# Masked graph attention on eight cores: three score banks, zero-tile products in the load phase, another order of projections and tail, one burst per attention product

## The chip, the cores and the metric

The kernel runs on the 8 cores of one Trainium2 chip. Each core works alone on two of the sixteen graphs; all hold all four weights. The metric is the device time of the slowest core in microseconds, as a median of several runs. Nothing is exchanged between cores.

## What is computed

```
x = layernorm(x + gnn(x, adj, Wq, Wk, Wv, Wo))         # x: 16 graphs x 512 nodes x 256, adj: 16 x 512 x 512

def gnn(x, adj, Wq, Wk, Wv, Wo):                        # 8 heads of 32
    q, k, v = heads(x @ Wq), heads(x @ Wk), heads(x @ Wv)
    scores = einsum('bhnd,bhmd->bhnm', q, k) / sqrt(32)
    attn = softmax(where(adj, scores, -inf), axis=-1)
    out = einsum('bhnm,bhmd->bhnd', attn, v)            # back to nodes x 256
    return relu(out) @ Wo
```

## The kernel before

**Steps.** A core has 2 graphs, 8 heads and 4 tiles of 128 nodes, so 64 pairs of head and tile: STEPS = 32 for a graph, in two groups of four heads (16 steps each). Here they are numbered 0 to 63 over both graphs; `s` in the code is the number within a graph `b`. For each step:

- `scores` (L278 on): one TensorE product of 128 x 512 from `stacks`, three stacked parts of Q and K, into a bank of `sc_ps`. The first four steps have no stack yet and take three products from `qk_parts`.
- `mask_and_min` (L681): VectorE adds the mask and finds the row minimum, from `sc_ps` into `probs`. This is called the masked tile.
- `exp` (L576): ScalarE's exponential in place, with the row sum into `den`.
- `turn` (L300): TensorE transposes the tile in four 128 x 128 products into a bank of `tr_ps` (two banks). This is called a turn.
- `copy_turned`: `tr_ps` into `probs_t`, on ScalarE for even steps (L586), on VectorE for odd ones (L696).

TensorE issues the score of step s + 3 (AHEAD = 3) just ahead of turn s. `sc_ps` has two banks, so that score waits for the masked tile of step s + 1. A turn waits for its exponential and for the copy of the turn two before it. On VectorE the masked tile of an even step s is followed by the copy of turn s - 3, on ScalarE the exponential of an even step s by the copy of turn s - 2.

**Work between the steps.** Everything else is written by hand between the steps, with `if s == n` in the queue of each engine. Each engine runs its queue in order, so a wait holds all that is behind it. On TensorE these are the projections of Q and K (`project_qk`, in two halves `c` of the 256 inputs) and of V (`project_v`), each cut into pieces of six or three products, which are called pieces; `spread_rden` (L344, 32 small products that bring the inverted row sums to the layout of the output); `attend` (L353), the attention-times-V product of a group, in two halves of 16 products, called the attention product; and `project_out_whole`. A projection of Q or K leaves a bank in two passes: ScalarE writes a rounded high part (`high_qk`, L599), then VectorE the rest, the low part (`low_qk`, L706), which counts `s_qklo` up. The low parts of graph 0 are 1 to 4 of that semaphore, those of graph 1 are 5 to 8. When a low part is there its bank is free and, once both parts of Q and K are there, the SP queue sends the stacks (`stack`, L233).

**Banks of PSUM.** Eight: two of `sc_ps`, two of `tr_ps`, two of `av_ps` (one for each group's attention product), two of `work_ps` for all projections and spreads.

**The start.** Weights and x land from 3.7 us on, in the order in which SP issues them. TensorE first does eight products of zero tiles (`warm`, L427), then the first projections (L317 to L321, each half of x as soon as it is cast): Q and K of group 0, Q of group 1, two scores, K of group 1, two scores, turn 0. ScalarE casts the two halves of x (`high_x`, L591), VectorE computes what the cast left (`low_x`, L701).

**The tail.** The last group of graph 1 is done in three parts of tiles (PARTS): `spread_part` (L391), `attend_part` (L376), `relu_part`; then the output projection of a tile (`project_out_tile`): three products of group 0 of the heads, its base (L419), and one of the last group (L421), which waits for the relu of its part. Tile 3 adds x with an identity product (L417) in TensorE. VectorE takes the statistics of a tile (L774) and normalises it (L788), GpSimd computes the inverse root, SP stores the tile.

## Time and profile before

| | us |
|---|---|
| median of three runs | 112.83 (112.53 to 113.15) |
| the profiled execution | 113.01 |
| its span on core 6, the slowest | 110.8 |
| spans of cores 0 to 7 | 109.6, 108.4, 108.8, 110.1, 109.6, 109.3, 110.8, 108.1 |
| busy on core 6: TensorE, VectorE, ScalarE, GpSimd | 101.2, 82.9, 75.1, 30.7 |

The span is the time from the first to the last instruction of the core's program; 2.2 us of the profiled execution lie around it. A timeline row gives start, duration, engine, line, operation, what is written and read, and in brackets the idle time ahead of it with what ended it. Transposes and products overlap, so the start of one to the start of the next tells more than their durations. The granted clock of TensorE is a share of 2.4 GHz.

### The profile page before, as it was taken

What the parts mean: (1) busy time and instruction counts of PE and PEld (TensorE: products, weight loads), DVE (VectorE), ACT (ScalarE), POOL (GpSimd) and SP (SyncE); (2) the same over time, 40 slices, a digit from 0 to 9 for tenths busy, and PEclk for the clock granted to TensorE, in tenths of its full rate; (3) what the DMA queues carried; (4) which work ended last, traced back from release to release, by engine and by line L of the source; (5) the groups of instructions that cost most, each with busy time, mean ns of one, the idle gap of its engine ahead of it and who ended that gap; (6) DMA issues with size and microseconds to landing.
All of it is one profiled execution on the core that took longest, in us unless ns stands there. A gap on an engine that the chain in (4) does not pass through costs nothing.

```text
span 110.8 us, 2337 instructions; the slowest of 8 cores (108.1 to 110.8 us)
## 1 busy us (share of the span) xinstructions
PE 101.2 (91%) x798; PEld 71.4 (64%) x798; DVE 82.9 (75%) x220; ACT 75.1 (68%) x182; POOL 30.7 (28%) x36
## 2 busy tenths in 40 slices
PE   5949999999999999999998999989999999989920
PEld 2325766799788876539995384759965486657810
DVE  0415579997979996468999671998999779576862
ACT  4223246899999899377999966689967868590000
POOL 2000460199000072405185000060000006992420
PEclk9996799999999999999999999999999999999995
DMA  3579478994899389400058820000005000003222
GB/s 61 136 234 328 177 187 202 259 216 116 198 235 327 93 203 206 104 4 0 0 121 203 201 48 0 3 0 6 0 0 189 6 3 0 0 0 126 70 95 95
DMA packets 9082, 12.33 MB, mean 111 GB/s; under 512 B 1072, under 2 KB 4656, under 8 KB 9072
## 3 DMA queue, kind: packets, MB, share of 16 engines
q1 hardware_dynamic: 9072, 12.19, 41.5%
q8 instruction: 6, 0.10, 0.5%
q14 instruction: 4, 0.03, 0.1%
HBM read 5.24 MB, written 1.05 MB: 57 GB/s over the span
## 4 chain that ended last, share of the span: by engine, by line
PE 59%; DVE 9%; issue 6%; ACT 5%; DVEq 1%; POOLq 1%; POOL 1%
PE tr_ps L300 18%; PE sc_ps L291 11%; PE av_ps L353 10%; PE work_ps L331 5%; PE work_ps L306 5%; DVE probs L681 3%; ACT probs L576 3%; PE av_ps L376 3%; PE work_ps L399 3%; DVE probs_t L696 2%; ACT probs_t L586 2%; PE work_ps L344 2%; DVE relu_t L731 1%; PE av_ps L344 1%; DVE row_min L681 1%
## 5 line engine op out<-in xcount | busy, mean ns | idle before, releaser
L576 ACT ACTIVATE probs<-probs,row_min 128x512 f32<-128x512 f32 x64 | 46.3, 725 | 12.0 <-DVE row_min L681 11.8
L681 DVE CUSTOM_DVE_ANT_0 probs<-sc_ps,mask 128x512 f32<-128x512 f32 x64 | 43.3, 684 | 13.8 <-PE sc_ps L291 11.5
L300 PE MATMUL tr_ps<-ident,probs 128*128 128x128 f32 x256 | 39.2, 275 | 1.5 <-DVE probs_t L696 0.4
L300 PEld LDWEIGHTS tr_ps<-ident,probs 128*128 128x128 f32 x256 | 30.9, 140 | 9.3 <-DVE probs_t L696 3.4
L291 PE MATMUL sc_ps<-stacks 96*128 96x512 f32 x60 | 27.5, 459 | 0.6 <-DVE row_min L681 0.5
L696 DVE COPY probs_t<-tr_ps 128x512 f32<-128x512 f32 x32 | 22.0, 686 | 0.0
L586 ACT COPY probs_t<-tr_ps 128x512 f32<-128x512 f32 x32 | 18.4, 575 | 4.0 <-PE tr_ps L300 3.4
L291 PEld LDWEIGHTS sc_ps<-stacks 96*128 96x128 f32 x60 | 11.3, 188 | 8.5 <-issue 4.8
L902 POOL TENSOR_SCALAR mask<-adj_in 128x512 bf16<-128x512 int32 x4 | 7.7, 1930 | 22.4 <-DVE row_min L681 22.4
L576 ACT ACTIVATION_READ_ACCUMULATOR probs<-probs,row_min 128x1 f32 x64 | 12.2, 191 | 0.0
L353 PE MATMUL av_ps<-probs_t,v_sb 128*32 128x512 f32 x96 | 11.5, 595 | 0.0
L917 POOL CAST xt_hi<-relu_t 128x512 fp32r<-128x512 f32 x3 | 1.8, 612 | 30.5 <-DVE relu_t L731 30.4
L599 ACT CAST qk_parts<-work_ps 128x512 fp32r<-128x512 f32 x6 | 3.5, 586 | 2.8 <-PE work_ps L321 2.3
L353 PEld LDWEIGHTS av_ps<-probs_t,v_sb 128*32 128x32 f32 x96 | 2.7, 109 | 4.1 <-issue 4.1
L681 DVE DVE_READ_ACCUMULATOR2_ANT row_min<- 128x1 f32 x64 | 5.3, 83 | 0.0
L331 PE MATMUL work_ps<-w_hi,xt_hi 128*128 128x256 f32 x16 | 5.2, 323 | 0.0
L706 DVE TENSOR_TENSOR qk_parts<-work_ps,qk_parts 128x512 fp32r<-128x512 f32 x6 | 4.1, 687 | 1.4 <-ACT qk_parts L599 1.4
L947 POOL TENSOR_SCALAR w_in<-v_sb,mean_var,rstd 128x256 f32<-128x256 f32 x4 | 4.9, 1226 | 0.2 <-POOL rstd L944 0.2
L892 POOL CAST w_hi<-w_in 128x512 fp32r<-128x512 f32 (+1 forms) x3 | 1.6, 542 | 11.4 <-DMA w_in<-in_L_gnn_Wk 10.1
L427 PE MATMUL sc_ps<-warm 128*128 128x512 bf16 x8 | 3.6, 631 | 1.2 <-DVE warm L803 1.2
L331 PE MATMUL work_ps<-w_lo,xt_hi 128*128 128x256 f32 x16 | 4.5, 281 | 0.0
L331 PE MATMUL work_ps<-w_hi,xt_lo 128*128 128x256 f32 x16 | 4.5, 281 | 0.0
(119 smaller groups left out, 130.4 us busy)
## 6 DMA issues: line engine op xcount, KB each, us to landing
stacks<-qk_parts SPq DMA_DIRECT2D x45, 128.0 KB, 2.4
xt_in<-in_x_t SPq DMA_DIRECT2D x4, 256.0 KB, 3.0
adj_in<-in_adj SPq DMA_DIRECT2D x4, 256.0 KB, 8.0
x_res<-in_x SPq DMA_DIRECT2D x2, 512.0 KB, 4.0
adj_in<-in_adj SPq DMA_DIRECT2D x1, 1024.0 KB, 7.9
out<-w_in SPq DMA_DIRECT2D x1, 512.0 KB, 3.8
out<-adj_in SPq DMA_DIRECT2D x4, 128.0 KB, 1.7
w_in<-in_L_gnn_Wq SPq DMA_DIRECT2D x2, 128.0 KB, 4.8
```

What stands on the lines that cost most here:

```text
L291: pe.matmul(sc_ps[:, s % 2, :], stacks[:, 0, HG * g + h, cols(t)], stacks[:, 1, HG * g + h, :], start=True, stop=True).then_inc(s_scored, 1)
L300: last = pe.transpose(tr_ps[:, s % 2, cols(m)], probs[:, s % SLOTS, cols(m)], ident[:])
L306: last = pe.matmul(dst, wp[:, which, c, cols(g)], xp[:, b, c, :], start=(c == 0 and n == 0), stop=(c == DT - 1 and n == 2))
L331: last = pe.matmul(work_ps[:, bank, i * D:(i + 1) * D], xp[:, b, c, cols(t)], wp[:, 2, c, :], start=(n == 0), stop=(n == 3 * DT - 1))
L353: last = pe.matmul(av_ps[h * DK:(h + 1) * DK, g, :], v_sb[:, b, m, c0:c0 + DK], probs_t[g][:, h, m, :], start=(m == 0), stop=(m == NT - 1))
L576: act.activation(probs[:, s % SLOTS, :], probs[:, s % SLOTS, :], ACT.Exp, bias=row_min[:, s:s + 1], scale=-1.0, accum_out=den[:, g, HG * t ...
L586: act.copy(probs_t[g][:, h, :, cols(t)], tr_ps[:, s % 2, :].rearrange("p (m n) -> p m n", m=NT)).then_inc(s_copied_a, 1)
L681: start_met(dve.tensor_tensor_reduce(probs[:, s % SLOTS, :], sc_ps[:, s % 2, :], mask[:, t, :], 1.0, 3.0e38, ALU.add, ALU.min, row_min[:, ...
L696: dve.tensor_copy(probs_t[g][:, h, :, cols(t)], tr_ps[:, s % 2, :].rearrange("p (m n) -> p m n", m=NT)).then_inc(s_copied_v, 1)
L706: dve.tensor_tensor(qk_parts[:, g, LOW[which], :], src, qk_parts[:, g, HIGH[which], :].bitcast(F32), ALU.subtract).then_inc(s_qklo, 1)
L902: start_met(pool.tensor_scalar(mask[:, t, :], adj_in[:, t, :], 0.0, NEG_EDGE, ALU.is_equal, ALU.mult)).then_inc(s_mask, 1)
L947: start_met(pool.tensor_scalar(out_sb[:, t, :], z[:, t, :], mean_var[0][:, t, 0:1], rstd[0][:, t:t + 1], ALU.subtract, ALU.mult)).then_inc ...
```

## The change

- `sc_ps` has three banks, used in turn, and `av_ps` one. A score now waits for the masked tile of the step before the one it waited for; each attention product waits for the relu of the one before it. Spreads go to `work_ps`.
- Five zero-tile products (`keep_busy`, 2 and 3) stand between the first projections. Turn 0 comes after the first half of Q of group 1; its second half and K of group 1 come behind turns 0 and 1. VectorE casts the second half of x, and Q of group 0 leaves its bank in two portions: the first 128 columns by VectorE alone, the rest by ScalarE and VectorE.
- The pieces of projections, the low and high parts and the copies out of `work_ps` have other step numbers and banks.
- The attention product of a group is issued without steps between its halves.
- In the tail, parts and tiles are placed earlier (tile 2 and the base of tile 3 ahead of the last part), ScalarE copies the last turn, the variances come in two groups and not three, and one store is issued from ScalarE's queue.

```diff
-    NORMS = ((0, 1), (1, 2), (2, 4))
+    NORMS = ((0, 2), (2, 4))
...
-        sc_ps = psum("sc_ps", [P, 2, N])
+        sc_ps = psum("sc_ps", [P, BANKS, N])
...
-        av_ps = psum("av_ps", [P, NG, N])
+        av_ps = psum("av_ps", [P, N])
...
+        def bank(b, s):
+            return (STEPS * b + s) % BANKS
...
-            return (av_ps[:, 1], work_ps[:, 1], work_ps[:, 0])[2 * b + g]
+            return work_ps[:, (0, 1, 0)[2 * b + g]]
...
-                if b or s >= 2:
-                    pe.wait_ge(s_masked, STEPS * b + s - 1)
+                if b or s >= BANKS:
+                    pe.wait_ge(s_masked, STEPS * b + s + 1 - BANKS)
...
+            def keep_busy(n):
+                for _ in range(n):
+                    pe.matmul(sc_ps[:, 0, :], warm[:, :P], warm[:], start=True, stop=True)
...
-            for c in range(DT):
-                project_qk_first(0, 0, work_ps[:, 1, :], (c,))
-                project_qk_first(1, 0, work_ps[:, 0, :], (c,))
-            project_qk_first(0, 1, av_ps[:, 0, :])
+            project_qk_first(0, 0, work_ps[:, 1, :], (0,))
+            keep_busy(2)
+            project_qk_first(1, 0, work_ps[:, 0, :], (0,))
+            keep_busy(3)
+            project_qk_first(0, 0, work_ps[:, 1, :], (1,))
+            project_qk_first(1, 0, work_ps[:, 0, :], (1,))
+            project_qk_first(0, 1, av_ps[:], (0,))
...
-                        if s == 20:
+                        if s == 22:
                             copied(0, GS)
-                            pe.wait_ge(s_qklo, 4)
+                            pe.wait_ge(s_qklo, 7)
                             spread_rden(0, 0)
                             attend(0, 0, (0, 1))
-                        if s == 23:
+                        if s == 22:
                             attend(0, 0, (2, 3))
...
                         if s == 3:
                             copied(1, 0)
-                            pe.wait_ge(s_rden, 1)
+                            pe.wait_ge(s_relu, 1)
                             attend(0, 1, (0, 1))
-                        if s == 6:
+                        if s == 3:
                             pe.wait_ge(s_vc, 3)
                             spread_rden(0, 1)
                             attend(0, 1, (2, 3))
...
-                        if s == 24:
+                        if s == 26:
                             pe.wait_ge(s_z, 2)
                             spread_part(0)
-                        if s == 26:
                             attend_part(0)
+                        if s == 29:
+                            spread_part(1)
+                            attend_part(1)
+                        if s == 28:
+                            project_out_tile(0)
                         if s == 30:
-                            spread_part(1)
-                            project_out_tile(0)
+                            project_out_tile(1)
                         if s == 31:
-                            attend_part(1)
+                            project_out_tile(2)
+                        if s == 31:
+                            project_out_base(3)
...
-            project_out_tile(1)
             spread_part(2)
             attend_part(2)
-            project_out_tile(2)
-            project_out_tile(3)
+            project_out_last(3)
...
+            dve.wait_ge(s_x[1], 16)
+            dve.tensor_copy(xt_hi[:, 0, 1, :], xt_in[:, 1, :]).then_inc(s_xhi, 1)
...
-                        if s == 19:
-                            low_qk(1, 0, 1, work_ps[:, 1, :])
-                        if s == 21:
-                            low_qk(1, 1, 1, work_ps[:, 0, :])
-                        if s == 29:
+                        if s == 25:
+                            low_qk(1, 0, 1, work_ps[:, 0, :])
+                        if s == 27:
+                            low_qk(1, 1, 1, work_ps[:, 1, :])
+                        if s == 27:
                             relu(0, 0)
...
+            act.wait_ge(s_t_norm, NT)
+            act.dma_start(out_d[1, :, 2], out_tiles[:, 2]).then_inc(s_out, 16)
```

Three places in the order of instructions. TensorE at the first attention product of graph 0, from turn 20 before (the x3 rows are the rest of a turn; `s_qklo` is waited for up to 4):

```order
L300 MATMUL tr_ps<-ident,probs 128x128 [waits s_exped,s_copied_a]
L300 MATMUL tr_ps<-ident,probs 128x128 x3
L344 MATMUL av_ps<-ident,rden 32x128 [waits s_qklo,s_recip,s_copied_v,s_copied_a]
L344 MATMUL av_ps<-ident,rden 32x128 x15
L353 MATMUL av_ps<-probs_t,v_sb 32x512 x8
L291 MATMUL sc_ps<-stacks 128x512 [waits s_masked]
L300 MATMUL tr_ps<-ident,probs 128x128 [waits s_exped,s_copied_v]
```

The same place in the changed kernel, from turn 22 (`s_qklo` is waited for up to 7):

```order
L315 MATMUL tr_ps<-ident,probs 128x128 [waits s_exped,s_copied_a]
L315 MATMUL tr_ps<-ident,probs 128x128 x3
L359 MATMUL work_ps<-ident,rden 32x128 [waits s_qklo,s_recip,s_copied_v,s_copied_a]
L359 MATMUL work_ps<-ident,rden 32x128 x15
L368 MATMUL av_ps<-probs_t,v_sb 32x512 x16
L306 MATMUL sc_ps<-stacks 128x512 [waits s_masked]
L315 MATMUL tr_ps<-ident,probs 128x128 [waits s_exped,s_copied_v]
```

The spread writes `work_ps` and no longer `av_ps`, and the attention product follows whole, two turns later. VectorE in the changed kernel from masked tile 25 on, with low part 7, masked tile 26 and the copy of turn 23, masked tile 27, low part 8 and the first relu:

```order
L739 ISA probs,row_min<-sc_ps,mask 128x512 [waits s_scored,s_turned,s_const]
L739 ISA row_min 128x1
L764 TENSOR_TENSOR qk_parts<-work_ps,qk_parts 128x512 [waits s_qkhi]
L739 ISA probs,row_min<-sc_ps,mask 128x512 [waits s_scored,s_turned,s_const]
L739 ISA row_min 128x1
L754 COPY probs_t<-tr_ps 128x4x128 [waits s_turned]
L739 ISA probs,row_min<-sc_ps,mask 128x512 [waits s_scored,s_turned,s_const]
L739 ISA row_min 128x1
L764 TENSOR_TENSOR qk_parts<-work_ps,qk_parts 128x512 [waits s_qkhi]
L789 SCALAR_TENSOR_TENSOR relu_t<-av_ps,rden_t 128x512 [waits s_av,s_rden]
```

Before, low parts 7 and 8 stood behind masked tiles 19 and 21, and the relu behind masked tile 29. TensorE in the tail of the changed kernel, from the spread of the first part to the start of tile 0:

```order
L410 MATMUL work_ps<-ident,rden 32x128 [waits s_t_recip,s_z]
L410 MATMUL work_ps<-ident,rden 32x128 x7
L395 MATMUL av_ps<-probs_t,v_sb 32x256 [waits s_relu,s_copied_v,s_copied_a]
L395 MATMUL av_ps<-probs_t,v_sb 32x256 x15
L306 MATMUL sc_ps<-stacks 128x512 [waits s_masked]
L315 MATMUL tr_ps<-ident,probs 128x128 [waits s_exped,s_copied_v]
L315 MATMUL tr_ps<-ident,probs 128x128 x3
L306 MATMUL sc_ps<-stacks 128x512 [waits s_masked]
L315 MATMUL tr_ps<-ident,probs 128x128 [waits s_exped,s_copied_a]
L315 MATMUL tr_ps<-ident,probs 128x128 x3
L447 MATMUL sc_ps<-w_hi,xt_hi 128x256 [waits s_masked,s_rlo]
```

The first part's product now waits for `s_relu` 3, the relu of the group before, where it waited for 2; two steps lay between its spread and it before.

## Rows read from the trace of the kernel before

**Rows 1.** Spans of cores 0 and 6 with their mean granted clock.

```profile
core 0: 109.6 us, clock 1.000
core 6: 110.8 us, clock 0.972
```

**Rows 2.** Page of core 6: busy us of each engine, share, instructions.

```profile
PE 101.2 (91%) x798; PEld 71.4 (64%) x798; DVE 82.9 (75%) x220; ACT 75.1 (68%) x182; POOL 30.7 (28%) x36
```

**Rows 3.** Core 6: two windows (length, busy of PE, PEld, DVE, ACT, POOL, clock), turn 0.

```profile
6.00:8.00 2.00, 0.47 (x2) 0.19 (x1) 0.42 (x1) 0.41 (x1) 0.00 (x0) 1.00 0.81 257
10.00:12.00 2.00, 2.00 (x6) 1.58 (x5) 0.77 (x2) 1.05 (x2) 0.40 (x1) 0.50 0.94 342
...
18.14 0.66 PE L300 MATMUL tr_ps<-ident,probs 128*128 128x128 f32 x4
```

**Rows 4.** Timeline of core 0: start, duration, engine, operation.

```profile
8.18 0.62 ACT L591 CAST xt_hi<-xt_in 128x512 fp32r<-128x512 f32 x1 [1.77 <-DMA xt_in<-in_x_t]
...
10.73 1.39 DVE L706 TENSOR_TENSOR qk_parts<-work_ps,qk_parts 128x512 fp32r<-128x512 f32 x2 [0.55 <-ACT qk_parts L599]
...
12.06 1.65 PE L285 MATMUL sc_ps<-qk_parts 32*128 32x512 f32 x6
...
14.80 1.28 POOL L894 TENSOR_TENSOR w_lo<-w_in,w_hi 128x512 fp32r<-128x512 f32 x1
...
15.00 1.37 DVE L687 TENSOR_SCALAR mask<-adj_in 128x512 bf16<-128x512 int32 x1
...
16.84 0.66 PE L300 MATMUL tr_ps<-ident,probs 128*128 128x128 f32 x4
```

**Rows 5.** Timeline of core 6, TensorE: turns 27, 28 and 29.

```profile
53.38 0.60 PE L300 MATMUL tr_ps<-ident,probs 128*128 128x128 f32 x4
...
54.05 0.60 PE L300 MATMUL tr_ps<-ident,probs 128*128 128x128 f32 x4
...
55.44 0.60 PE L300 MATMUL tr_ps<-ident,probs 128*128 128x128 f32 x4
```

**Rows 6.** Core 6, TensorE: turns 4, 20, 23, 35, 51, and around the halves.

```profile
23.22 0.60 PE L300 MATMUL tr_ps<-ident,probs 128*128 128x128 f32 x4
...
41.80 0.66 PE L300 MATMUL tr_ps<-ident,probs 128*128 128x128 f32 x4 [0.19 <-ACT probs_t L586]
42.39 1.08 PE L344 MATMUL av_ps<-ident,rden 128*32 128x128 f32 x32
43.29 1.90 PE L353 MATMUL av_ps<-probs_t,v_sb 128*32 128x512 f32 x16
45.12 0.51 PE L291 MATMUL sc_ps<-stacks 96*128 96x512 f32 x1
...
47.16 0.66 PE L300 MATMUL tr_ps<-ident,probs 128*128 128x128 f32 x4
...
49.60 0.50 PE L291 MATMUL sc_ps<-stacks 96*128 96x512 f32 x1
...
61.28 0.63 PE L300 MATMUL tr_ps<-ident,probs 128*128 128x128 f32 x4
...
82.04 0.66 PE L300 MATMUL tr_ps<-ident,probs 128*128 128x128 f32 x4
```

**Rows 7.** Core 6, VectorE: low part, masked tile 22, copy, masked tile 24.

```profile
40.98 0.68 DVE L706 TENSOR_TENSOR qk_parts<-work_ps,qk_parts 128x512 fp32r<-128x512 f32 x1
41.58 0.68 DVE L681 CUSTOM_DVE_ANT_0 probs<-sc_ps,mask 128x512 f32<-128x512 f32 x1
...
42.19 0.68 DVE L696 COPY probs_t<-tr_ps 128x512 f32<-128x512 f32 x1
...
45.80 0.69 DVE L681 CUSTOM_DVE_ANT_0 probs<-sc_ps,mask 128x512 f32<-128x512 f32 x1 [2.32 <-PE sc_ps L291]
```

**Rows 8.** Core 6, end: TensorE from tile 3's start, the last statistics.

```profile
104.61 0.59 PE L417 MATMUL tr_ps<-x_res,ident 128*128 128x256 f32 x2
...
105.40 0.59 PE L421 MATMUL tr_ps<-w_in,relu_t 128*128 128x256 f32 x2
...
106.03 0.43 DVE L774 BATCH_NORM_STATS2 stats<-tr_ps 128x6 f32<-128x256 f32 x1
```

247 lines of the change are left out of this document (144 added, 103 removed).

## Prediction

> **What bounds the kernel now.** I read the cores first. The slowest, core 6, spans 110.8 us and was granted less clock than core 0, which spans 109.6 [rows 1]. The profiled execution took 113.0 us, so 2.2 us lie outside its span; it stands 0.2 us above the median of the three runs, 112.8 us. Sums below are made against the 110.8 us span and 2.2 is added.
>
> Then the shares: TensorE is busy 91% of the span, VectorE 75%, ScalarE 68% [rows 2]. A busy TensorE may still be waiting, so I read its timeline and measured from the start of one turn (four transposes) to the next. I number turns and scores 0 to 63 over both graphs. A plain step (one score product, one turn) takes 0.67 us, one with a piece of projection 1.39, so a piece costs 0.70 [rows 5]. The two other engines need less than 1.39 but more than 0.67: on VectorE, a masked tile takes 0.61 and a copy out of PSUM or a low part 0.60 [rows 7], and with one copy for two steps that is 0.91 a step; ScalarE has an exponential in every step too. **So the turn loop is bound by TensorE where pieces lie between the steps and by the other two where none do.** Anchors give what TensorE waits, as elapsed time less the nominal sum. Turn 4 to turn 20: 18.58 elapsed, 16 x 0.67 + 10 x 0.70 = 17.7 nominal, 0.9 waited. Turn 35 to turn 51: 20.76 elapsed, nominal 16 x 0.67, 4 x 0.70 for the output projection and 2.96 + 2.08 for the two halves of an attention product, 18.6, so 2.1 waited. Turn 23 to turn 35, in the same way (12 steps, 4 pieces, a half): 1.2 waited [rows 6].
>
> Before the loop, core 6 ran products at the half clock (0.50 of full, so 1.2 GHz, from 10 to 12 us, after TensorE had waited for the key weight: 0.47 us busy of 2 between 6 and 8) and reached turn 0 at 18.14 [rows 3]; core 0 kept the full clock and reached it at 16.84 [rows 4]. The 1.3 us return as 1.2 in the spans.
>
> **The start.** Five zero-tile products go between the first projections. At the full clock one is about as long as the products beside it; they fill time in which TensorE waited for weights, and cost at most 0.3 on a core whose key weight lands late, as core 6's, since three of them then stand ahead of the second half of Q. Cover gone, they cost 5 x 0.23. If they hold the clock, core 6 gets core 0's 1.2 back: net -0.9 (bounds -1.2 and 0).
>
> Now core 0's rows [rows 4]. x's second half is cast from 8.18. VectorE does it now, and it costs between nothing and the 0.69 of its next operation; I take 0.4, the cast on ScalarE being 0.62. The K projection then ends at 10.6, its high part on ScalarE at 11.2, its low part (0.69, half of the 1.39 of two) at 12.0, the rest of Q's low part at 12.45, the first score at 12.4, the first masked tile starts at 12.95. Three more scores of 0.75 follow (two were 1.65), turn 0 starts at 14.75, not 16.84. That is not 2.1 won: nine projection products, 3 x 0.70, moved behind turn 0. The SP queue's stack transfers wait for the same low part and start 0.3 later than before; the score that reads them is 0.1 behind their landing. Turn 4 then starts at 14.75 + 4 x 0.67 + 4 x 0.70 = 20.25 with one V piece still owed; before, it started 1.2 ahead of core 6's 23.22, at 22.0 [rows 6]. Gain 22.0 - 20.25 - 0.7 = 1.05 (bounds 1.05 and 0.3).
>
> One thing there could take 0.4. A mask of 0.42 us on VectorE took 1.37 while GpSimd did w_lo at 14.80 [rows 4]. Masks now come about 0.5 us earlier, the third at 14.6, just ahead of that operation; I take nothing and keep 0.4 for the range. The Trainium skill, "SBUF — State Buffer", section "SBUF: two separate sides", calls the port pair that VectorE and GpSimd share "an exclusive lock", which goes to whichever operation starts first, the other waiting for all of it. The trace agrees, with that 1.37 ending as GpSimd's 1.28 ends. By the rule the mask that starts ahead of w_lo is not held and the term is 0; by the row alone, if it comes second again, 0.4.
>
> **Turns 4 to 22.** No bank or low part is late in the new order: each piece waits for a low part that VectorE finishes 0.1 us or more earlier. With three score banks a score waits for a masked tile one earlier, always done. I take the 0.9 us of waits as gone (bounds -0.9 and 0).
>
> **The first whole product.** Ahead of it TensorE waits for s_qklo 7, since the spread denominators now go to the work_ps bank of that projection, and VectorE makes this low part only after masked tile 25. Score 25 goes out just ahead of turn 22, and a mask starts 0.68 after its score (45.12 to 45.80, [rows 6, 7]), the low part 0.61 after the mask, and takes 0.69. Counted from turn 22, masked tile 24 starts at -0.3, the copy of turn 21, queued next, at +0.3, masked tile 25 at +0.9, the low part at +1.5, and it is done at +2.24; the burst could have started at +0.59. **TensorE waits 1.65 us** (bounds 1.05, without the copy, and 1.8), with nothing queued that could go ahead, and VectorE and ScalarE then run dry for the whole burst. The one burst saves a second entry: turn to next score was 3.32 and 2.44, together 5.76, less about 0.36 that the second turn needs anyway, 5.4; in one it is 0.59 to the spread, 0.90 for it, and 3.55 for the two halves, a half being 1.83, together 5.04 [rows 6]. That is -0.35. And turn 23 came at 47.16, where 45.12 + 0.34 + 2 x 0.67 = 46.8 was due: 0.35 more that goes. Sum +0.95.
>
> **Turn 23 to 35.** With 0.68 from score to mask, and low part 8 and a relu (0.60 each) now both ahead of masked tile 28, copy 25 ends 5.0 after the burst, and turn 27 starts there, 0.8 late. Three smaller waits make 1.6 us, before it was 1.2 and 0.2 around the half that left: +0.5 (bounds 0 and 1).
>
> **Turn 35 to 51.** Behind the second burst relu(0,1) delays turns 39 to 41; I count 0.6 + 0.4 + 0.45, and 0.4 at turn 51: 1.85, against 2.1. The merge gives 0.3. Sum -0.55 (bounds -1.5 and 0).
>
> **Turn 51 to the end.** Before, turn 51 to TensorE's end took 105.40 + 0.59 - 82.04 = 23.95 [rows 6, 8]. Now: 5.1 to the score behind the whole burst; from there 6.0 to turn 58 (0.34 + 6 x 0.67 and 1.6 of waits, as behind the other bursts, with ScalarE's copy of the spread in turns 57 and 58); 3.4 for the spread and the product of the first part. That product waits 0.5: there is one av_ps bank, so it needs relu(1,0), which is queued on VectorE behind masked tiles 58 and 59, four statistics and their mean and ends 7.5 after the burst, where TensorE could start at 7.05. Then 5.65 to turn 63 (four turns, a tile, a part, a tile) and 4.75 to the end of TensorE (tile 2, base 3, the last part, and 0.6 from the last relu, which the base of tile 3, 0.8 from 104.61 to 105.40, hid before [rows 8]). That is 24.9, +0.95. The last statistics came at 106.03, just after TensorE's last product; now two normalisations are queued ahead of them, +0.3. In all +1.25 (bounds 0.3 and 2). The last store's issue on ScalarE's queue saves nothing: the store waits for the tile, not for the queue.
>
> **Sum**: -0.9 - 1.05 - 0.9 + 0.95 + 0.5 - 0.55 + 1.25 = -0.7, a span of 110.1, **112.3 us**.
>
> **The rivals.** *The clock falls all the same* on one core: for it, zero products come where TensorE still waits about 1 us for the key weight; against it, the eight warm-up products are zero tiles too and the clock was full after them. 112.3 + 1.2 = 113.5. *The single av_ps bank decides, slower than before*: TensorE has nothing beside attend_part(0), so each microsecond by which VectorE's queue is late is one on the span; one mask and one copy more (1.2) ahead of relu(1,0) give 113.5, two 114.7; it costs from the point at which relu(1,0) ends more than 7.05 us after the burst. For it: VectorE is dry through the burst and has 16 operations to that relu. Against: only 0.5 by my count. *The third bank buys more, faster*: the waits that I charge behind the three bursts, 1.6 + 1.45 + 1.6, fall by a third: 112.3 - 1.5 = 110.8. For it: scores stand ready one step earlier; against: these waits are for copies of turns, which no score bank relieves. That the two halves don't merge is no case: nothing stands between them.
>
> **Numbers.** Sum 0.50 (own range 111.7 to 112.9, two fifths of it below 112.27), third bank 0.22, clock 0.14, av_ps 0.14. A run can tell 0.5% from no change, so the bounds are 112.27 and 113.39. Faster 0.22 + 0.21 = 0.43; slower 0.27, nearly all of the last two; the same 0.30. Range 110.8 to 113.9.
>
> **What would show it.** On a core that arrives as core 6 did: turn 4 near 20.6, turn 22 near 40.3, a wait of 1.65 us ahead of the first spread, turn 35 near 60.0, turn 51 near 80.2, TensorE's end near 105.1; PEclk full from 8 us on for all cores. Wrong if that wait is under 1 us, if a core falls to 1.2 GHz, if attend_part(0) waits over 1.2, or if the waits between turns 4 and 22 are not gone.

## The result: 115.6 us instead of 112.9, and the profile after

The changed kernel takes 115.59 us (median of 4 runs, 115.05 to 116.56); the kernel before, beside it, 112.94 (112.53 to 113.15). The ratio is 1.019 (95% interval 1.0145 to 1.0241): slower, where 112.3 and a range of 110.8 to 113.9 were forecast. Ratios, here and below, compare the undisturbed runs of each kernel (no die held back as a whole, no more than 1.5% above the fastest); medians hold all runs.

The spans of the profiled execution (116.56 us in all) come first, with the mean granted clock of each core. They answer to [rows 1].

```profile
core 0: 114.2 us, clock 0.969
core 1: 110.6 us, clock 0.982
core 2: 111.5 us, clock 0.979
core 3: 111.7 us, clock 0.981
core 4: 110.5 us, clock 0.983
core 5: 112.3 us, clock 0.978
core 6: 113.1 us, clock 0.981
core 7: 110.0 us, clock 0.994
```

Between 8 us and 100 us every core but core 7 spent 3.4 us or more at half the clock (1.2 GHz); I call that a fall. In the kernel before only cores 3 and 6 fell, at 8.75 and 9.11. The same 92 us on three cores, busy time of PE, PEld, DVE, ACT, POOL and then the granted clock:

```profile
8.00:100.00 92.00, 86.33 (x670) 63.39 (x671) 73.16 (x191) 67.68 (x169) 22.41 (x22) 0.96 0.43 111
...
8.00:100.00 92.00, 86.97 (x725) 65.08 (x725) 74.86 (x196) 70.14 (x176) 25.85 (x25) 0.98 0.41 109
...
8.00:100.00 92.00, 86.66 (x731) 64.64 (x731) 75.28 (x199) 70.06 (x177) 26.49 (x25) 1.00 0.41 110
```

These are cores 0, 1 and 7: the clock is 0.96 where there were two falls, 0.98 with one, 1.00 with none. From the page of core 0, the busy line that answers to [rows 2] and the granted clock in 40 slices, in which both dips stand (TensorE itself is less busy than before, 88% of the span instead of 91%):

```profile
PE 100.5 (88%) x803; PEld 72.3 (63%) x803; DVE 83.1 (73%) x221; ACT 74.0 (65%) x182; POOL 30.2 (26%) x35
...
PEclk9995997699999999999999999999999999999999
```

**Where the clock falls.** Core 1, two windows, and then TensorE's timeline through them:

```profile
12.00:14.00 2.00, 2.00 (x10) 1.32 (x8) 1.73 (x5) 0.82 (x2) 0.61 (x1) 1.00 0.54 158
14.00:16.00 2.00, 2.00 (x9) 1.65 (x9) 1.87 (x4) 0.81 (x2) 1.28 (x1) 0.61 0.90 212
```

```profile
10.43 0.39 PE L336 MATMUL av_ps<-xt_lo,w_hi 128*128 128x512 f32 x1
10.86 3.27 PE L300 MATMUL sc_ps<-qk_parts 32*128 32x512 f32 x12
14.06 0.78 PE L315 MATMUL tr_ps<-ident,probs 128*128 128x128 f32 x4
14.49 0.78 PE L332 MATMUL av_ps<-xt_hi,w_hi 128*128 128x512 f32 x1
15.07 0.63 PE L334 MATMUL av_ps<-xt_hi,w_lo 128*128 128x512 f32 x1
```

TensorE is busy without a gap, 2.00 of 2 us, all through the first four scores, twelve products in a row that read 32 rows each; right behind them the clock halves, and a projection product takes 0.63 from start to end instead of 0.39. The last zero-tile products ran 2.1 us ahead of these scores, at the full clock. Cores 2 and 4 fell in the same place and in the same way, at 14.63 and 14.55, cores 6 and 0 behind turn 0, at 16.74 and 18.30.

Two cores also fell in the old place, as many as before: core 0 at 8.06 and core 5 at 8.30. TensorE had waited there for the key weight, behind the two zero-tile products (core 0, then core 5):

```profile
8.01 0.72 PE L332 MATMUL work_ps<-xt_hi,w_hi 128*128 128x512 f32 x1 [1.31 <-ACT w_hi L673]
```

```profile
8.43 0.77 PE L332 MATMUL work_ps<-xt_hi,w_hi 128*128 128x512 f32 x1 [1.59 <-ACT w_hi L673]
```

From the cast of x's second half to turn 4 core 0, with two falls, needs 24.40 - 8.24 = 16.2 us, core 7, with none, 12.9. Cores 1, 2, 4 and 5, with one, need 13.5 to 14.0, so one fall cost them 0.6 to 1.1. Core 6 needs 16.3 with one fall on record. Its first projection products took 0.63 instead of 0.39 up to 9.8 us, as at the half clock, though the record of the clock, which begins at 9.92 on this core, makes a window there read 1.00. A core that hasn't reached the full clock since its start is missing from the count of falls.

Core 3 kept its clock there and lost it elsewhere. Its TensorE around the first burst, and a window there:

```profile
42.62 1.89 PE L359 MATMUL work_ps<-ident,rden 128*32 128x128 f32 x32 [1.83 <-DVE qk_parts L764]
44.21 4.60 PE L368 MATMUL av_ps<-probs_t,v_sb 128*32 128x512 f32 x32
```

```profile
42.00:44.00 2.00, 1.38 (x29) 1.41 (x33) 0.37 (x1) 0.78 (x2) 0.59 (x1) 0.68 0.90 210
```

It waited 1.83 us for the low part, and the spread and products behind that wait ran at the half clock (1.89 and 4.60).

**The schedule without the clock.** Core 7 never fell, so it shows the new order alone. TensorE: turns 4 and 22, the first burst and turn 23, turns 35 and 51, the first part's products, and the last products:

```profile
20.53 0.38 PE L315 MATMUL tr_ps<-ident,probs 128*128 128x128 f32 x2
...
40.47 0.60 PE L315 MATMUL tr_ps<-ident,probs 128*128 128x128 f32 x4
42.90 1.08 PE L359 MATMUL work_ps<-ident,rden 128*32 128x128 f32 x32 [1.82 <-DVE qk_parts L764]
43.77 3.64 PE L368 MATMUL av_ps<-probs_t,v_sb 128*32 128x512 f32 x32
47.34 0.51 PE L306 MATMUL sc_ps<-stacks 96*128 96x512 f32 x1
47.69 0.60 PE L315 MATMUL tr_ps<-ident,probs 128*128 128x128 f32 x4
...
60.38 0.33 PE L315 MATMUL tr_ps<-ident,probs 128*128 128x128 f32 x1
...
80.59 0.66 PE L315 MATMUL tr_ps<-ident,probs 128*128 128x128 f32 x4
...
93.31 1.93 PE L395 MATMUL av_ps<-probs_t,v_sb 128*32 128x256 f32 x32 [0.46 <-DVE relu_t L789]
...
104.34 0.70 PE L452 MATMUL tr_ps<-w_in,relu_t 128*128 128x256 f32 x2 [0.48 <-DVE relu_t L796]
```

| | before, core 6 [rows 6, 8] | forecast | core 7 |
|---|---|---|---|
| turn 4 to turn 35 | 38.06 | 39.4 | 39.85 |
| wait ahead of the first spread | none | 1.65 | 1.82 |
| turn 35 to turn 51 | 20.76 | 20.2 | 20.21 |
| turn 51 to TensorE's end | 23.95 | 24.9 | 24.45 |
| wait of the first part for relu(1,0) | none | 0.5 | 0.46 |
| turn 4 to the end of the span | 87.6 | 89.5 | 89.5 |

(One piece of V, 0.7, moved behind turn 4, so of the 1.9 more in the last line 1.2 are cost.)

**The start.** GpSimd's low part and VectorE's third mask on core 3:

```profile
13.79 1.28 POOL L961 TENSOR_TENSOR w_lo<-w_in,w_hi 128x512 fp32r<-128x512 f32 x1
```

```profile
13.99 1.36 DVE L745 TENSOR_SCALAR mask<-adj_in 128x512 bf16<-128x512 int32 x1
```

The mask began 0.2 after that operation and took 1.36, where an undisturbed one takes 0.42. From the cast of x's second half (7.51 and 7.65) to turn 4 (20.26 and 20.53) cores 3 and 7 need 12.75 and 12.9. In the kernel before core 0 needed 22.05 - 8.18 = 13.9 [rows 4], and cores 1, 2 and 7, whose casts started at 7.44, 7.67 and 6.97, needed 13.4 to 13.6. Less the 0.7 of V still owed, the new start is between 0.2 worse and 0.4 better, not 1.05 better. Turn 0 came 6.3 and 6.8 behind the cast, where 6.6 was forecast; from turn 0 to turn 4 it took 6.4 and 6.0 instead of 5.5.

### The profile page after: what moved, and what is told of

It is laid out like the page before. It is cut to its first block, busy times and chain, and to the rows that moved or that the text cites. A ratio compares the mean times of both kernels' runs of the same rounds, so it can differ in the third digit from the quotient of the medians.

```text
span 114.2 us, 2350 instructions; the slowest of 8 cores (110.0 to 114.2 us)
## 1 busy us (share of the span) xinstructions
PE 100.5 (88%) x803; PEld 72.3 (63%) x803; DVE 83.1 (73%) x221; ACT 74.0 (65%) x182; POOL 30.2 (26%) x35
## 3 DMA queue, kind: packets, MB, share of 16 engines
HBM read 5.24 MB, written 1.05 MB: 55 GB/s over the span
## 4 chain that ended last, share of the span: by engine, by line
PE 45%; DVE 17%; SPq 7%; issue 6%; DMA 4%; ACT 4%; POOLq 1%; POOL 1%; DVEq 1%
PE tr_ps L315 14%; PE av_ps L368 9%; SPq L241 7%; PE sc_ps L306 7%; DVE probs L739 6%; DVE probs_t L754 5%; DMA stacks<-qk_parts 4%; PE work_ps L359 3%; PE work_ps L418 3%; PE av_ps L395 2%; DVE qk_parts L764 2%; ACT probs L629 2%; PE work_ps L346 2%; DVE relu_t L789 2%; ACT probs_t L639 1%
## 5 line engine op out<-in xcount | busy, mean ns | idle before, releaser
L739 DVE CUSTOM_DVE_ANT_0 probs<-sc_ps,mask 128x512 f32<-128x512 f32 x64 | 43.1, 686 | 15.8 <-PE sc_ps L306 13.9
L315 PE MATMUL tr_ps<-ident,probs 128*128 128x128 f32 x256 | 39.8, 278 | 2.7 <-DVE probs_t L754 1.4
L639 ACT COPY probs_t<-tr_ps 128x512 f32<-128x512 f32 x33 | 19.0, 576 | 9.6 <-PE tr_ps L315 9.1
L754 DVE COPY probs_t<-tr_ps 128x512 f32<-128x512 f32 x31 | 21.3, 686 | 0.3 <-PE tr_ps L315 0.3
L629 ACT ACTIVATION_READ_ACCUMULATOR probs<-probs,row_min 128x1 f32 x64 | 12.3, 192 | 0.0
L461 PE MATMUL sc_ps<-warm 128*128 128x512 bf16 x13 | 5.7, 595 | 1.2 <-DVE warm L861 1.2
L332 PE MATMUL work_ps<-xt_hi,w_hi 128*128 128x512 f32 x6 | 4.0, 663 | 1.3 <-ACT w_hi L673 1.3
L359 PE MATMUL work_ps<-ident,rden 128*32 128x128 f32 x96 | 3.2, 274 | 1.8 <-DVE qk_parts L764 1.8
L359 PEld LDWEIGHTS work_ps<-ident,rden 128*32 128x32 f32 x96 | 2.6, 109 | 3.4 <-ACT probs_t L639 2.0
```

Of the source, the lines that this page charges most:

```text
L315: last = pe.transpose(tr_ps[:, s % 2, cols(m)], probs[:, s % SLOTS, cols(m)], ident[:])
L359: last = pe.matmul(dst[h * DK:(h + 1) * DK, cols(t)], rden[:, g, s:s + 1].broadcast_to([P, DK]), ident[:], start=True, stop=True)
L461: pe.matmul(sc_ps[:, 0, :], warm[:, :P], warm[:], start=True, stop=True)
L629: act.activation(probs[:, s % SLOTS, :], probs[:, s % SLOTS, :], ACT.Exp, bias=row_min[:, s:s + 1], scale=-1.0, accum_out=den[:, g, HG * t ...
L639: act.copy(probs_t[g][:, h, :, cols(t)], tr_ps[:, s % 2, :].rearrange("p (m n) -> p m n", m=NT)).then_inc(s_copied_a, 1)
L739: start_met(dve.tensor_tensor_reduce(probs[:, s % SLOTS, :], sc_ps[:, bank(b, s), :], mask[:, t, :], 1.0, 3.0e38, ALU.add, ALU.min, row_mi ...
```

## The experiments

Two theories stood at the outset. By the first, the clock falls in new places because the start was put in another order. By the second, the new waits of the schedule are what costs, and the clock is incidental. Ratios are to the kernel before, run on the same chip. Of a profile I count the cores with a fall. Where only the mean granted clock of a core over its whole span is at hand, I take the share of cores under 0.988. That share is compared only among kernels with the same tail, since a fall near the end counts in it too.

### The projections ahead of turn 0 again

```diff
-            project_qk_first(0, 1, av_ps[:], (0,))
+            project_qk_first(0, 1, av_ps[:])
...
             scores(0, 1)
+            pe.wait_ge(s_qklo, 2)
+            project_qk_first(1, 1, work_ps[:, 1, :])
             scores(0, 2)
```

(and the three pieces behind turns 0 and 1 are gone)

> The changed kernel with one part undone: the second half of Q of group 1 and K of group 1 (nine full-width products) stand ahead of turn 0 again, between the second and the third score, where they stood before. Theory C (clock): the changed start lets the half clock come back on most cores, at 14 to 18 us, right after twelve score products over 32 rows in a row with waits between them; seven of eight cores of the changed kernel show such a stretch of 3.4 us somewhere. Then no core, or at most one or two, falls between 13 and 20 us here, turn 1 comes within 1 us of turn 0, and the median is 1 to 2 us below the changed kernel's 115.6, so 113.6 to 114.6. Theory S (schedule): the loss is in the waits behind turn 22 and in the tail, and the start is no worse than before. Then the median stays within 0.5 us of 115.6.

Measured: 114.46 us, ratio 1.005 (0.9993 to 1.0113), 1.1 below the changed kernel. By the ratios (1.019 and 1.005) it is 1.6. None of the eight cores fell between 8 and 18 us; core 5 did at 18.5, in a wait of 1.82 for stacks, and core 1 behind the wait ahead of the first burst. On the six cores without a fall, the cast of x's second half to turn 4 takes 12.8 to 13.3, no less than on cores 3 and 7 of the changed kernel (12.75 and 12.9). So the new order costs nothing while the clock holds, and its 1.6 us come by the clock.

### More zero tiles, and none

```diff
+            keep_busy_tr(2)
             scores(0, 0)
+            keep_busy_tr(2)
             scores(0, 1)
+            keep_busy_tr(1)
             scores(0, 2)
+            keep_busy_tr(2)
```

(zero-tile products as the five there are, into the second turn bank)

> The changed kernel with its order kept, but seven more zero-tile products (0.22 us each at the full clock) into a free bank of tr_ps: two ahead of the first score, two behind it, one behind the second, two behind the third. Theory C: TensorE's falls at 14 to 18 us come from the low activity of that stretch, so they go or become rare, and the median falls by 0.5 to 1.5 us although up to 1.1 us of products that stand in no wait is added. If zero tiles don't hold the clock, the falls stay and the median rises by 0.5 to 1 us. Theory S expects the rise alone.

```diff
             project_qk_first(0, 0, work_ps[:, 1, :], (0,))
-            keep_busy(2)
             project_qk_first(1, 0, work_ps[:, 0, :], (0,))
-            keep_busy(3)
```

> The changed kernel without its five zero-tile products between the first projections. If they hold the clock between 8 and 12 us, as I forecast, more cores fall there than two of eight, and the median rises by 0.3 to 1 us. If they only delay, cores whose key weight lands late gain 0.3 us and the number of falls at 8 us stays: median within 0.4 us of 115.6. Both theories leave the falls at 14 to 18 us as they are.

Measured: with seven more 116.75, ratio 1.032 (1.014 to 1.050); with none 114.62, ratio 1.015 (1.004 to 1.025). With seven more only core 2 fell at the start (for 6.8 us, and core 3 fell behind the burst's wait), not six cores: the clock held, but each core paid the products. On the cores without a fall turn 4 came 14.0 to 14.6 behind the cast, about 1.5 us later. With none, four cores fell at 12.3 to 13.6, and three others ran their products at 0.63 from the beginning to 10.3 or later, which the record of the clock doesn't show; no core fell at 8, and the time is 1.0 lower, where I had expected it to rise. Neither run beats the kernel before, so the number of zero tiles isn't the cure within this order.

### The low parts of the last projection earlier

```diff
-                        if s == 22:
+                        if s == 20:
                             high_qk(1, 0, 1, work_ps[:, 0, :])
-                        if s == 24:
+                        if s == 22:
                             high_qk(1, 1, 1, work_ps[:, 1, :])
...
-                        if s == 25:
+                        if s == 21:
                             low_qk(1, 0, 1, work_ps[:, 0, :])
-                        if s == 27:
+                        if s == 23:
                             low_qk(1, 1, 1, work_ps[:, 1, :])
```

> The changed kernel with high and low parts 7 and 8 (K and Q of group 1 of graph 1) back to steps 20 and 22 on ScalarE and 21 and 23 on VectorE, so that the low part for which the first attention product waits is there when turn 22 is done. Theory S: the wait of 1.83 us ahead of the first spread goes, and turn 27 comes 0.6 us earlier behind it: 2.2 us less on every core, turn 35 on an undisturbed core at 58.2 and not 60.4, median 113.4. Theory C grants that the wait goes but holds that the rest of the loss is in the start, so it expects the same 1.8 to 2.2 us here and, with the start mended as well, a kernel at or below the one before. If the loop takes the time back behind turn 23, median at or above 114.8.

Measured: 113.44, ratio 1.003 (0.998 to 1.0075), 2.1 below the changed kernel. The wait of 1.8 ahead of the spread is gone and turn 22 to turn 35 takes 17.4 instead of 19.9; turn 4 to turn 22 takes 1.0 more, with a wait of 0.8 ahead of turn 21, since a low part now stands ahead of a copy of a turn. Net 1.45 a core, close to the 1.65 that I had charged. No core falls in the burst any more; four still fall at 13.1 to 14.8. Two separate losses, then: the burst's wait in the schedule, and the clock at the start.

### Both together

The first and the last edit above, joined.

> Both earlier edits together: the rest of the first graph's second Q and the K half stand ahead of turn 0 again, and the high and low parts of the last Q and K projection of graph 1 are made two to four steps earlier. If the two causes add (clock falls that come from the changed start, and the wait ahead of the first burst), this takes off both: the slowest of the cores should fall from 113.3 (changed kernel, mean) by 1.5 and by 1.3 to about 110.5, the median time to about 112.3 to 112.6, ratio to the kernel before about 0.995, and fewer than a third of the cores should show a half-clock stretch (the one inside the burst gone, since the wait ahead of it is). If the two are one cause, seen twice, the time stays at 113.4 as each alone gave.

Measured: 112.86, ratio 0.995 (0.991 to 0.9994). No profiled core fell between 8 and 100 us. By the ratios the two edits take off 1.4% and 1.7% alone and 2.4% together: most of the two adds up, and this is level with the kernel before, or just ahead.

### The lock of GpSimd and VectorE

```diff
                 pool.wait_ge(s_whi[name], 1)
+                if name == "v":
+                    pool.wait_ge(s_mask0, 3)
                 pool.tensor_tensor(w_lo[:, i, :, c], w_in[:, i, :, c], w_hi[...],
```

> The changed kernel, with one wait more on GpSimd: the low part of the V weight is made only after VectorE's third mask, so that the mask and this operation can't meet. In the changed kernel that mask took 0.7 to 1.4 us instead of 0.42 on six of eight cores. If the meeting costs the start what the two durations say, every mask takes 0.42, turn 4 comes 0.3 to 0.9 earlier behind the landing of x's second half (12.8 to 13.05 before, on cores of full clock), and the time falls by 0.3 to 0.8, to about 115. If the masked tiles had slack there, turn 4 and the time stay within 0.2. GpSimd's low part then ends about 1.3 later, which is still 2 us ahead of the first V piece.

Measured: 115.61, ratio 1.014 (1.007 to 1.021), the same as the changed kernel. The third mask takes 0.42 on all cores (in the changed kernel it was longer on five, not six, and on the other three the first or second was), but the fourth now meets the operation and takes 0.96 to 0.98 (core 5, VectorE and GpSimd):

```profile
15.81 0.98 DVE L745 TENSOR_SCALAR mask<-adj_in 128x512 bf16<-128x512 int32 x1
```

```profile
15.21 1.30 POOL L963 TENSOR_TENSOR w_lo<-w_in,w_hi 128x512 fp32r<-128x512 f32 x1 [0.78 <-DVE mask L745]
```

On the four cores without a fall, turn 4 came 12.2 to 12.7 behind the cast of x's second half instead of 12.75 and 12.9, so the meeting of the third mask costs about 0.4 at the start (an estimate from these two groups). It doesn't show in the time, since four cores still fell. The Trainium skill, "SBUF — State Buffer", section "SBUF: two separate sides", speaks of a lock that the first comer holds to its end. The trace agrees: a mask that comes second ends 0.28 us after GpSimd's operation (here at 16.79 and 16.51, on core 3 of the changed kernel at 15.35 and 15.07), and moving one operation only chose another mask.

### Zero tiles alone, in the kernel before

```diff
+                for _ in range(2 - 2 * c):
+                    pe.matmul(sc_ps[:, 0, :], warm[:, :P], warm[:], start=True, stop=True)
                 project_qk_first(1, 0, work_ps[:, 0, :], (c,))
+                for _ in range(3 - 3 * c):
+                    pe.matmul(sc_ps[:, 0, :], warm[:, :P], warm[:], start=True, stop=True)
```

> The kernel before, with nothing but the five zero-tile products between its first projections. My forecast counted on them for -0.9: it says no core falls to the half clock at 8 to 13 us any more (2 of 8 did), and the slowest core gains 0.9 to 1.2. The rival, which the run of the changed kernel without them speaks for: falls come elsewhere or as often as before (about a third of the cores), the products cost each core 0 to 1.2 us at turn 0, and the time rises by 0.3 to 1.2, to 113.5 to 114.3.

Measured: 112.81, ratio 0.994 (0.989 to 0.998). No profiled core fell. Over all runs, the share of cores with a mean granted clock under 0.988 went from 0.40 to 0.11. So in this kernel the zero tiles do what the forecast said in the place that it said, for 0.6 to 0.7 us, and the rival (falls elsewhere, more time) didn't come. Two limits: in the profiled execution no core waited over 0.4 us for the key weight, so it doesn't show what they do in a wait like those of 1.31 and 1.59 in the changed kernel. And the slowest core of it, core 7 with 110.6, ran its first products at 0.63, the half clock's duration, until 9.9 us, which neither count sees:

```profile
9.26 0.63 PE L321 MATMUL work_ps<-xt_lo,w_hi 128*128 128x512 f32 x1
```

### The order of the start alone, in the kernel before

To the kernel just shown:

```diff
-            project_qk_first(0, 1, av_ps[:, 0, :])
+            project_qk_first(0, 1, av_ps[:, 0, :], (0,))
...
             scores(0, 1)
-            project_qk_first(1, 1, av_ps[:, 1, :])
             scores(0, 2)
...
+                        if s == 0:
+                            project_qk_first(0, 1, av_ps[:, 0, :], (1,))
+                            project_qk_first(1, 1, av_ps[:, 1, :], (0,))
+                        if s == 1:
+                            project_qk_first(1, 1, av_ps[:, 1, :], (1,))
```

(with their high and low parts on ScalarE and VectorE where the changed kernel has them)

> The kernel before with the five zero-tile products and with one thing more: the nine projection products that stood between the first scores and turn 0 go behind turns 0 and 1, as in the changed kernel; its two score banks, its bursts and its tail stay. If this order of the start is what brings the half clock (in the changed kernel six of eight cores lost it between 8 and 18 us), the share of cores that fall goes from 0.11 to over 0.5 and the median from 112.8 to 114 or more. If the falls belong to the three banks, whose third score follows the second at once, the share stays under 0.2 and the time within 0.5 of 112.8.

Measured: 115.02, ratio 1.018 (1.011 to 1.025), 2.2 above the kernel that it is made from (2.8 by the ratios). Seven of eight cores fell between 12.8 and 21.9, four of them for 6.8 us on end (core 1 from 13.66 to 20.49); the share of cores with a mean clock under 0.988 is 0.91. Core 3 is the only one that kept its clock. From the cast to turn 4 it needs 13.8, as the full-clock cores there do (13.4 to 14.0); the cores with a fall need 15.3 to 17.25. So this one edit brings a slowdown as large as the whole into a kernel with two score banks, the old bursts and the old tail, and all of it comes by the clock.

### Zero tiles in the place of the moved projections

```diff
             scores(0, 1)
+            for _ in range(9):
+                pe.matmul(tr_ps[:, 1, :], warm[:, :P], warm[:], start=True, stop=True)
             scores(0, 2)
```

(to the kernel above)

> The kernel before with the order of the start as in the changed one, and nine zero-tile products (128 rows) where the nine projection products had stood, between the second and the third score. Without them 7 of 8 profiled cores fell to the half clock between 12.8 and 21.9 us. If 128-row products among the 32-row ones hold the clock, at most one or two of eight fall, turn 0 comes near 16.4 and turn 4 near 22 (2.1 us of products, of which about 1.1 fills waits for masked tiles), and the median is about 114, against 115.0. If it is the place of the real work behind turn 0, five or more fall all the same and the median is 116 or more.

Measured: 114.40, ratio 1.016 (1.0085 to 1.023), and no profiled core fell; the share of cores with a mean clock under 0.988 is 0.12 instead of 0.91. The time gains only 0.6, since the nine products cost about what the falls did: from the cast to turn 4 all cores need 15.0 to 15.65, where core 3 above needed 13.8. Windows 12 to 14 and 14 to 16 us of core 1, first without and then with the nine products:

```profile
12.00:14.00 2.00, 1.53 (x6) 0.78 (x5) 1.85 (x6) 1.14 (x3) 1.05 (x2) 0.92 0.81 202
14.00:16.00 2.00, 2.00 (x7) 1.25 (x7) 1.75 (x4) 1.31 (x4) 1.11 (x1) 0.50 0.93 212
```

```profile
12.00:14.00 2.00, 2.00 (x11) 0.82 (x10) 1.85 (x6) 0.89 (x3) 0.22 (x1) 1.00 0.79 217
14.00:16.00 2.00, 2.00 (x9) 1.09 (x7) 0.60 (x2) 0.74 (x2) 1.11 (x2) 1.00 0.94 212
```

The real work behind turn 0 stands where it did, so its later place isn't what costs the clock. The zero tiles changed two things, though: they put 128-row products among the 32-row ones, and they filled two waits of 0.25 and 0.22 for masked tiles ahead of the fall at 13.66 (1.53 us busy of 2). Which of the two holds the clock, this pair can't tell. The changed kernel tells: its cores 1, 2 and 4 fell with no wait at all among the twelve 32-row products, and seven 128-row zero tiles around those products left one fall at the start, where six cores had fallen. Real 128-row products in that place did as well ("The projections ahead of turn 0 again").

The Trainium skill, "TensorE: Matmul & The Clock Gate", section "HAM oscillation — how this bites in real kernels", ties such a fall to gaps in which TensorE idles. Core 3 of the changed kernel agrees, with its wait of 1.83 ahead of the fall; core 1, busy for 2.00 of 2 when it fell, doesn't, and there the measurement decides.

### Scores that wait as with two banks

```diff
-                if b or s >= BANKS:
-                    pe.wait_ge(s_masked, STEPS * b + s + 1 - BANKS)
+                if b or s >= 2:
+                    pe.wait_ge(s_masked, STEPS * b + s - 1)
```

(to "Both together")

> The kernel with the projections first and the low parts early, but a score waits for the masked tile before the last again, as with two score banks; the third bank stands unused. My forecast gave the third bank 0.9 us between turns 4 and 22, and a rival 1.5 us more behind the bursts. By the forecast turn 4 to turn 22 takes 21.9 instead of 21.0 and the whole 0.9 longer (median 113.8); by the rival 2.4 longer in all (115.3); if the waits there belong to the copies of turns, which no score bank relieves, turn 4 to 22 changes by under 0.3 and the time by under 0.4.

> The kernel with projections first, low parts early, and scores that wait as with two banks, again, for a profile of all cores. Two undisturbed cores of the first run show turn 4 to turn 22 as 21.1 and 21.4 (21.0 with three banks), turn 35 to turn 51 unchanged at 20.2, and turn 51 to turn 60 as 17.8 and 17.9 against 15.6, one of them half clocked at 93 us for 3.4 us. If the third bank is worth what the forecast said, turn 4 to 22 should be 0.9 longer on all cores; by the two cores it is 0.1 to 0.4, and the price stands in the tail, 0.5 plus 1.7 of lost clock.

Measured: 115.68 (ratio 1.022, 1.009 to 1.0355), and 114.44 the second time. The first profiled execution took 533 us, so the stretches are read from the second. On cores that kept the clock, turn 4 to turn 22 takes 21.4 instead of 21.0, turn 22 to turn 35 17.6 instead of 17.4, turn 35 to turn 51 the same 20.2, turn 51 to turn 60 16.2 instead of 15.6. Core 1 in the tail, where a score has to wait for a masked tile that VectorE makes only after the statistics:

```profile
91.73 0.50 PE L306 MATMUL sc_ps<-stacks 96*128 96x512 f32 x1 [1.63 <-DVE row_min L732]
...
93.44 3.19 PE L395 MATMUL av_ps<-probs_t,v_sb 128*32 128x256 f32 x32
```

Behind the wait the clock halved, on four of eight cores. So in this kernel the third bank is worth 0.4 between turns 4 and 22, not 0.9, about 0.1 behind the first burst, nothing behind the second, where the rival had 0.5 each, and 0.6 in the tail, and it spares a fall there that neither forecast nor rival had.

### The zero tiles taken from "Both together"

```diff
-            keep_busy(2)
...
-            keep_busy(3)
```

> The same kernel without the five zero-tile products. With them, no profiled core of this kernel fell to the half clock between 8 and 100 us, where the kernel before, without them, has a third of its cores fall. If the five products hold the clock (as in the kernel before, where they alone took the share of cores that fell from 0.40 to 0.11), two or three of eight cores fall at 8 to 13 us again and the slowest core is 0.4 to 0.8 longer (median 113.3 to 113.7). If the early low parts or the order did it, no core falls and the time is the same or up to 0.5 less, since the products are gone.

Measured: 112.83, ratio 0.997 (0.991 to 1.003). One core fell, at 8.4; the time is that of the kernel with them. Over all runs, cores with a mean clock of 0.988 or more span 0.6 less without them, of which 0.4 is a difference between the two groups of runs (the kernel before shows it as well). So what they save in falls and what they cost in products can't be told apart here, and their gain in the kernel before, 0.6%, isn't found in this one.

### Bursts split again

```diff
-                        if s == 22:
+                        if s == 24:
                             attend(0, 0, (2, 3))
```

(to "Both together")

> The same kernel with the first attention product in two halves again, two turns apart. The forecast gave the merge 0.35, and 0.3 to 0.8 of waits behind it since VectorE and ScalarE run dry through a whole burst. If the first is the larger, turn 22 to turn 35 grows from 17.45 to 17.8 and the time by 0.3; if running dry is what costs, it shrinks by 0.3 to 1.0 and the time by as much.

Measured: 111.66, ratio 0.990 (0.984 to 0.995). Turn 22 to turn 35 takes 16.97 instead of 17.44: here TensorE's second entry into a burst costs less than VectorE and ScalarE, dry for the length of a whole one, lose.

Next, the statistics were moved to where VectorE stands idle: once on top of "Both together" with GpSimd's wait, and once on top of the kernel just shown, without that wait:

```diff
-                        if s == 26:
-                            node_stats(0)
...
+                        if s == 22:
+                            for n in range(NT):
+                                node_stats(n)
+                            node_mean_var()
+                        if s == 26:
+                            relu(1, 0)
```

> The first kernel of this group, with the wait of GpSimd, and with the statistics of graph 0's nodes (1.8 us on VectorE) moved from turn 58 into the third burst, where VectorE stands idle for 2.9 us, and the relu of graph 1's first half one step earlier. If VectorE bounds the stretch from the third burst to attend_part(0), as its row of 1.40 + 0.37 us ahead of masked tile 58 says, TensorE reaches the first part 1.2 to 1.8 us earlier and its wait of 0.46 is gone; the time is 1.5 to 2.2 below the first kernel of this group, about 110.5 (ratio 0.975 to 0.985). If TensorE or ScalarE bounds that stretch, the gain is under 0.5 and the ratio about 0.99.

> The kernel with the first attention product split, and the statistics of graph 0 and the relu of graph 1 placed as in the combined kernel (into the third burst, where VectorE is idle). There this took 0.67 us from turn 51 to TensorE's end on a core, the split took 0.48 from turn 22 to turn 35. If they add, the span is 107.5 to 107.8 on the mean and the median 111.0 to 111.3, ratio 0.985; if one covers the other, 111.7 as with the split alone.

Measured: 112.12, ratio 0.989 (0.985 to 0.993), on the first, and on the one with the split 111.93, ratio 0.990 (0.986 to 0.994). The wait of the first part for relu(1,0) is gone, and turn 51 to TensorE's end takes 23.8 instead of 24.45: 0.67, about half of the 1.2 that I expected at least. Of that, 0.46 is the wait that is gone. TensorE's other waits in that stretch, 0.19 and 0.2 for VectorE's copies of turns and 0.40 for ScalarE's, are the same with and without the edit. On the split it shows in the trace and not in the ratio (0.990 with and without), and the median of 111.0 to 111.3 that I expected was missed.

With the second and third products split too, on top of the latter:

```diff
                             spread_rden(0, 1)
+                        if s == 5:
                             attend(0, 1, (2, 3))
...
                             spread_rden(1, 0)
+                        if s == 21:
                             attend(1, 0, (2, 3))
```

> The same with the second and third attention products in halves, two turns apart, as well. If a whole burst costs there what it costs at the first place (VectorE and ScalarE run dry for 2.9 and 3.9 us in the third), turn 35 to turn 51 takes 19.7 instead of 20.2 and turn 51 to the end 0.3 to 0.5 less, and the median is 0.8 below the kernel above, about 110.3. If it was only the cover for the last projection's low part that the first split gave, both stretches grow by 0 to 0.35 each (a second entry into a burst, as the forecast priced it), and the time is 0 to 0.5 above.

Measured: 110.09, ratio 0.978 (0.971 to 0.9845): the fastest, ahead of both kernels (one profiled core fell, at 17.3). Turn 35 to turn 51 takes 19.5 instead of 20.2, turn 51 to TensorE's end 23.6 instead of 23.8. TensorE of core 0, the third product in two halves, behind turn 51:

```profile
77.55 0.66 PE L315 MATMUL tr_ps<-ident,probs 128*128 128x128 f32 x4
78.14 1.92 PE L368 MATMUL av_ps<-probs_t,v_sb 128*32 128x512 f32 x16
79.97 1.08 PE L359 MATMUL work_ps<-ident,rden 128*32 128x128 f32 x32
80.98 0.50 PE L306 MATMUL sc_ps<-stacks 96*128 96x512 f32 x1
81.31 0.60 PE L315 MATMUL tr_ps<-ident,probs 128*128 128x128 f32 x4
81.67 0.48 PE L306 MATMUL sc_ps<-stacks 96*128 96x512 f32 x1
81.99 0.60 PE L315 MATMUL tr_ps<-ident,probs 128*128 128x128 f32 x4
82.52 1.92 PE L368 MATMUL av_ps<-probs_t,v_sb 128*32 128x512 f32 x16
```

Scores start at 80.98 and 81.67, between the halves, so the other two engines have work before the second half and not only behind the whole burst.

## Why the prediction was wrong

- **The step that failed: the clock, "net -0.9".** The forecast gave the zero tiles the return of core 6's fall. Alone they do that, in the kernel before (0.6). In the changed kernel two cores fell in the old place all the same, behind waits of 1.31 and 1.59 for the key weight that the zero tiles ahead of them didn't fill. The larger part is another: the zero tiles stand ahead of the scores, and the same change took the nine 128-row products away from between the scores. I costed that move in time ("nine projection products, 3 x 0.70, moved behind turn 0") and never asked what was left for TensorE to run in the stretch. Undoing the move took 1.1 us off the median (1.6 by the ratios), making it alone in the kernel before added 2.2 (2.8). The slowest cores of the four runs span 113.3 on the mean, where the forecast had 110.1 and core 7, without a fall, has 110.0. If all of that is put down to the clock, its term was about +2.3 and not -0.9 (an estimate: the cores also differ in when their weights and x land).
- **The rival "the clock falls all the same"** was right in its event and far off in its size. It spoke of one core, one fall at the old place and 113.5. There were seven cores, four of them at a new place at the start only, core 5 at the old one, core 0 at both and core 3 in the burst, and a chance of 0.14 was too low for it.
- **The start, -1.05**, came out between +0.2 and -0.4. Turn 0 was met within 0.3; the miss lies between turns 0 and 4, 6.0 to 6.4 for 5.5. I had taken nothing for the third mask and GpSimd's operation; the meeting cost about 0.4 on the cores that kept their clock. The anchor was off as well: I measured the gain from core 0 (13.9 from the cast to turn 4), where three others needed 13.4 to 13.6.
- **Turns 4 to 22, -0.9**: nearly met in size, 19.95 on core 7 for the 19.7 forecast, and only in part for the reason given. The third bank is worth 0.4 there, by a run in another kernel; what took the rest of the waits no run shows. With the next two terms turn 4 to turn 35 takes 0.45 more than forecast.
- **The first whole product, +0.95**: the wait that it rests on was there, on all cores, 1.82 for 1.65, from the low part behind masked tile 25 as worked out. Not seen: that on core 3 the clock would fall behind it, which made turn 22 to turn 35 1.7 longer (21.58 for 19.90). The merge was priced at -0.35 from TensorE's own rows; the split of the first one shows that the whole burst costs 0.5 net.
- **Turn 35 to 51, -0.55**: met, 20.21 for 20.2. But this is no proof that the merge pays there: split, it takes 19.5.
- **The tail, +1.25**: turn 51 to TensorE's end cost +0.5 instead of +0.95, with the wait for relu(1,0) at 0.46 for 0.5, and what follows TensorE's end 0.15 instead of 0.3. The rival of the single av_ps bank did not come.
- **The third bank buys more**: it did not. Its waits behind the bursts were for copies, as the argument against it said.

So the walk through the queues held (turn 4 to the end of core 7: 89.5 for 89.5, if partly by errors that cancel), and the result still lay 3.3 us off, for one premise that the walk doesn't contain: that its durations hold at one clock.

## What to carry to other kernels

When work is moved off a stretch that TensorE runs through, ask not only whether the stretch has gaps afterwards but also which products are left in it, and read the granted clock of every core in the windows right behind it. A reordering can be priced correctly in every queue and lose more than all of it to 3.4 us at half the clock. And when a long product is merged into one burst, charge the engines that run dry in it, not only TensorE's entry that is saved: look for what they could do there, and try the split.

## What the runs showed of the hardware

- Between 8 and 100 us a stretch at the half clock is 3.41 us long or twice that (6.8), in every profile here. In the changed kernel one cost 0.6 to 1.1 us at the start and 1.7 in the burst.
- TensorE lost its clock while busy for 2.00 of 2 us, behind twelve 32-row products in a row (three cores of eight in the changed kernel). With seven 128-row zero tiles around these products one core of eight fell there; with nine such tiles between the second and third score in the kernel before, none. Zero tiles held the clock there as real products do.
- Waits of 1.6 to 1.8 us in the middle of a run at full clock brought the half clock on some cores (one of eight in the changed kernel, four of eight in the tail with two banks), and spared others at the same place. Behind the wait ahead of the first burst one core of eight fell in three profiles and none in two. Which cores, differs from run to run. Why one core falls and its neighbour doesn't stays open.
- A core can run at the half clock from its start to 10 us (products of 0.63 instead of 0.39), while the record of the clock, which begins later, makes its windows read 1.00: core 6 of the changed kernel, three cores in the run with no zero tiles.
- A mask on VectorE that starts during GpSimd's low part takes 0.7 to 1.4 us instead of 0.42, and ends 0.28 us after it.
